# A graph-attention and neighbour-sum kernel: a reordered opening, 9 comparisons on ScalarE in place of 10, and TensorE's loops written out

**Trace summary.** How to read it: one execution, slowest core, us unless ns; L and a number is a source line. 1 busy time by engine, 2 the same in 40 slices (tenths; PEclk the granted TensorE clock), 3 DMA queues, 4 the chain that set the end, 5 groups by cost and what they waited for, 6 DMA issues and landing times.

```text
span 773.2 us, 17381 instructions
## 1 busy us (share of the span) xinstructions
PE 690.3 (89%) x7288; PEld 564.3 (73%) x7288; DVE 498.8 (65%) x797; ACT 565.6 (73%) x815; POOL 243.8 (32%) x253
## 2 busy tenths in 40 slices
PE   2637698699889999979999999999999999999994
PEld 2516698599789999969989999999995444454542
DVE  0548976987948889876979979988786211111102
ACT  1446999999999999988999999999932132222223
POOL 2229923223733652740544405305313000000000
PEclk9877899899989999989999999999999999999998
DMA  8970999921870790690296110001006103332001
GB/s 190 142 134 16 166 106 136 182 28 83 132 75 1 175 112 4 169 113 9 97 126 67 24 35 15 2 2 29 2 2 233 41 14 136 137 133 107 32 14 27
DMA packets 36082, 62.77 MB, mean 81 GB/s; under 512 B 4516, under 2 KB 26276, under 8 KB 34468
## 3 DMA queue, kind: packets, MB, share of 16 engines
q0 software_dynamic: 18432, 16.79, 23.7%
q1 hardware_dynamic: 17568, 44.84, 19.7%
q10 hardware_dynamic: 8, 0.07, 0.1%
HBM read 95.16 MB, written 16.84 MB: 145 GB/s over the span
## 4 chain that ended last, share of the span: by engine, by line
PE 49%; ACT 37%; issue 5%; POOL 3%; DMA 3%; DVE 2%; SPq 1%; ACTq 0%; DVEq 0%; POOLq 0%
ACT ring L679 36%; PE ps L604 15%; PE ps L559 13%; PE ps L570 12%; PE ps L586 6%; DMA ring<-in_L_gnn_x_dram 3%; POOL sums L319 2%; PE ps L594 2%; PE ps L518 1%; PE ps L512 1%; POOL sums L318 1%; DVE x2top L798 1%; POOL ring L319 0%; ACT sums L708 0%; PE ps L612 0%
## 5 line engine op out<-in xcount | busy, mean ns | idle before, releaser
L679 ACT ACTIVATE ring<-s_all,dbig 128x512 fp8e4<-128x512 f32 x643 | 466.5, 855 | 8.7 <-PE ps L559 8.2
L559 PE MATMUL ps<-parts,ring 128*128 128x132 f16 x4096 | 413.9, 224 | 29.6 <-ACT sums L708 13.0
L570 PE MATMUL ps<-parts,maskT 128*128 128x260 f16 (+1 forms) x2048 | 382.7, 268 | 0.0
L559 PEld LDWEIGHTS ps<-parts,ring 128*128 128x128 fp8e4 x4096 | 322.3, 98 | 57.0 <-issue 32.1
L913 DVE TENSOR_SCALAR ring<-s_all,dneg 128x512 uint8<-128x512 f32 x381 | 201.9, 622 | 51.2 <-PE ps L559 50.8
L892 DVE TENSOR_TENSOR ring<-ring,maskT 128x2048 int32<-128x2048 int32 x64 | 149.3, 2333 | 22.7 <-ACT ring L679 22.6
L570 PEld LDWEIGHTS ps<-parts,maskT 128*128 128x128 fp8e4 x2048 | 163.1, 98 | 0.0
L1020 DVE TENSOR_TENSOR sums<-ps,xs 128x512 f32<-128x512 f32 x8 | 5.5, 692 | 134.5 <-PE ps L594 134.5
L436 POOL DMA_DIRECT2D mask<-in_adj_dram x128 | 79.9, 698 | 36.5 <-DVE maskT L829 22.7
L604 PE MATMUL ps<-maskT,mask 128*128 128x512 fp8e4 x384 | 89.6, 387 | 0.0
L768 ACT ACTIVATE s_all<-ps,bias 128x512 f32<-128x512 f32 x48 | 33.0, 687 | 61.5 <-PE ps L586 61.5
(11 more groups left out here) (106 smaller groups left out, 391.9 us busy)
## 6 DMA issues: line engine op xcount, KB each, us to landing
mask<-in_adj_dram POOLq DMA_DIRECT2D x128, 128.0 KB, 18.4
mask_words<-maskT SPq DMA_DIRECT2D x6, 2048.0 KB, 7.5
s_all<-s_rows SPq DMA_DIRECT2D x8, 1024.0 KB, 13.7
maskT<-mask_words SPq DMA_DIRECT2D x4, 2048.0 KB, 9.1
ring<-mask_words SPq DMA_DIRECT2D x2, 2048.0 KB, 11.0
xs<-in_x_dram SPq DMA_DIRECT2D x4, 512.0 KB, 9.1
ring<-in_L_gnn_x_dram SPq DMA_DIRECT2D x4, 512.0 KB, 16.0
x_sums<-sums SPq DMA_DIRECT2D x8, 256.0 KB, 10.6
```

The costliest lines, as they stand in the source:

```text
L559: mm = pe.matmul(ps[:, bank, at:at + HB], ringf8[:, c % RING, h, cols, k], head_parts[:, c * K + k, h], start=(c == 0 and k == 0 and (h == ...
L570: mm = pe.matmul(ps[:, 2 * t + 1, HB:HB + width], maskTf8[:, par, c, cols, k], z_x2_part[:, c * K + k, r, 0:width], start=False, stop=done ...
L679: return act.activation(ringf8[:, c % RING, h, :, k], s_all[:, par, h, :], ACT.Relu, bias=dbig[:, c * K + k, h:h + 1], scale=STEP_GAIN, sa ...
```

**Old kernel.**

| what | value |
|---|---|
| median of 3 runs | 775.47 us (773.71 to 776.27) |
| profiled execution | 774.95 us, span 773.2 us |
| PE busy | 690.3 us (89% of the span) |
| ACT busy | 565.6 us (73%) |
| DVE busy | 498.8 us (65%) |
| POOL busy | 243.8 us (32%) |
| chain that ended last, by engine | PE 49%, ACT 37%, issue 5%, POOL 3% |
| chain that ended last, by line | ACT L679 36%; PE L604 15%, L559 13%, L570 12% |

**Task.**

```python
# x, x2: 4096 x 128; adj: 4096 x 4096 of 0 and 1; 4 heads of 32
hp = (x @ W).reshape(n, H, FH)
s = einsum('nhf,hf->hn', hp, a[:, :FH]);  d = einsum('nhf,hf->hn', hp, a[:, FH:])
e = leaky_relu(s[:, :, None] + d[:, None, :], 0.2)
attn = softmax(where(adj > 0, e, -inf), axis=2)
x = layernorm(x + elu(einsum('hij,jhf->ihf', attn, hp)))
out1 = three_layers(adj @ x  * (2 + eps1), W1, b1)
out2 = three_layers(adj @ x2 * (2 + eps2), W2, b2)
out = layernorm(x + concatenate((out1, out2), 1) @ Wm.T + bm)
```

**Modification.**

- The scores of the first chunk no longer go through DRAM: TensorE multiplies with a weight repeated in all 128 columns, which leaves them on every partition. The other chunks' scores still go through DRAM.
- Operands are made in four groups of 8 tiles, all heads at once, and not head by head over all 32 tiles; VectorE makes the product that GpSimd made. The first chunk starts on the first group, and the rest are made between its groups.
- `x2` is split into its parts during the first chunk. From the third group on its columns ride in the mask's product, and the first two groups' columns come at the chunk's end; the separate pass L531 is gone.
- ScalarE makes 9 of a group's 16 comparisons in place of 10; in the first chunk it makes 10.
- The transposed x lies in the second chunk's mask buffer, so that mask is loaded once the scores have been made.
- TensorE's loops over chunks and over the second stage's passes are written out in its program; the other engines keep theirs.

```diff
...
 PARTS = 3
-ACT_STEPS = 10
-ACT_FIRST = 9
-EARLY = 2
+GROUP = 8
+ACT_STEPS = 9
+ACT_FIRST = 10
+X2_FROM = 2
...
-            return len(steps) if c == 0 else ACT_FIRST if c < NC - K else ACT_STEPS
+            return len(steps) if c == 0 else ACT_FIRST
...
+            pool.wait_ge(top_ready, 1)
...
-            pool.wait_ge(vz_scaled, 1)
-            pool.wait_ge(pe_pro, 3 * NC)
-            for j in range(2 * H):
-                wait(pool, second_ready, j + 1 - PARTS)
-                operand(pool, j)
...
+            pool.wait_ge(s_row_sums, 2)
             load_chunk(1)
...
+            pe.wait_ge(w_src_ready, 1)
+            pe.wait_ge(xt_even, 2)
+            pe.wait_ge(xt_odd, 2)
+            for h in range(H):
+                last = pe.matmul(ps[:, h, :], w_src_all[:, h, :], xT[:, 0:CH], start=True, stop=True)
+            last.then_inc(s_first_sums, 1)
...
             pe.wait_ge(gin_w_landed, 16 * (2 * L + 6))
-            pe.wait_ge(act_pro, 2 * NC + 2)
+            pe.wait_ge(xw_ready, 5)
+            pe.wait_ge(ds_ready, 5)
             for j in range(2 * L + 2):
-                last = pe.transpose(ps[:, j // 4, (j % 4) * P:(j % 4 + 1) * P], wraw[:, j, :], ident[:])
-            last.then_inc(pe_pro, 1)
-            pe.wait_ge(act_pro, 3 * NC + 1)
-
-            def add_x2(par, t, c, k, start, stop):
+                last = pe.transpose(ps[:, 4 + j // 4, (j % 4) * P:(j % 4 + 1) * P], wraw[:, j, :], ident[:])
+            last.then_inc(wt_turned, 1)
+            pe.wait_ge(xw_ready, NC)
+            pe.wait_ge(ds_ready, NC)
+            for half in range(2):
+                if half == 1:
+                    pe.wait_ge(wt_ready, 1)
+                for g in range(half * 4, half * 4 + 4):
+                    last = pe.matmul(ps[0:H, g, :], wext[:, F + H:F + 2 * H], xT[:, g * CH:(g + 1) * CH],
+                                     start=True, stop=True)
+                last.then_inc(s_row_sums, 1)
+            pe.wait_ge(s_row_ready, 2)
...
-            wait_apart(pe, [(x2_second, 1)])
-            for t in range(K):
-                wait_apart(pe, [(turned, t + 1)])
-                for c in range(NC):
-                    for k in range(K):
-                        add_x2(0, t, c, k, c == 0 and k == 0, c == NC - 1 and k == K - 1)
-            pe.wait_ge(second_ready, 2 * H)
...
+                    if first and c % 2 == 0:
+                        pe.wait_ge(second_ready, c + 2)
+                    if first and c == X2_FROM:
+                        pe.wait_ge(x2_second, 1)
...
-                            width = H * G if first else H * G + F
+                            width = H * G if first and c < X2_FROM else H * G + F
...
                                 mm = pe.matmul(ps[:, 2 * t + 1, HB:HB + width],
...
+                        if done and first:
+                            for c2 in range(X2_FROM):
+                                for k in range(K):
+                                    mm = add_x2(par, t, c2, k, c2 == X2_FROM - 1 and k == K - 1)
+                        if done:
                             mm.then_inc(acc_done, 1)
 
-            attention_chunks(pe, attend)
+            for n in range(NC):
+                attend(n, n % 2)
...
-            with pe.Fori(0, (NC - 4) // 2) as i:
-                gather(i * 2 + 4, 0, gin_masks[0], (mask_landed[0], i * 16 + 16), layers(i * 2 + 3), 2)
-                gather(i * 2 + 5, 1, gin_masks[1], (mask_landed[1], i * 16 + 16), layers(i * 2 + 4), 2)
+            for p in range(4, NC):
+                gather(p, p % 2, gin_masks[p % 2], (mask_landed[p % 2], (p // 2 - 1) * 16), layers(p - 1), 2)
...
+            for g in range(0, NC, 2):
+                act.wait_ge(xt_turned, g + 1)
+                act.activation(xT[:, g * CH:(g + 1) * CH], ps[:, g, :], ACT.Copy).then_inc(xt_even, 1)
+            act.wait_ge(s_first_sums, 1)
+            act.activation(s_all[:, 0, :, :], ps[:, 0:H, :], ACT.Copy).then_inc(s_first, 1)
...
+            act.wait_ge(wt_turned, 1)
             act.activation(wt[:].rearrange("p l n -> p (l n)"),
-                           ps[:, 0:2, :].rearrange("p b n -> p (b n)"), ACT.Copy).then_inc(act_pro, 1)
...
-
-            act.wait_ge(x2_scale, 1)
-            act.activation(x2part[:, 0], x2raw, ACT.Copy, scale=x2top[:, 2:3]).then_inc(x2_first, 1)
-
-            for j in range(2 * H):
-                h, q = j // 2, j % 2
+            def first_parts(j):
+
                 act.wait_ge(den_cols, j + 1)
                 act.wait_ge(part_ready, j + 1)
-                act.activation(vz_part[:, :, 0, q, h, :], part[j % PARTS],
+                act.activation(group_parts[:, operand_tiles(j), 0, j % 2, :],
+                               part[j % PARTS].rearrange("p (t h) g -> p t (h g)", h=H),
                                ACT.Copy).then_inc(first_ready, 1)
...
+            def compare_first():
+
+                act.wait_ge(dbig_ready, 1)
+                act.wait_ge(s_first, 1)
+                for k, h in steps[0:4]:
+                    greater(0, 0, 0, k, h)
+                act.wait_ge(exp_ready, 1)
+                act.activation(vz[:, 0], ds[:, :, 0:H], ACT.Exp).then_inc(vz_ready, 1)
+                act.activation(vz[:, 1], ds[:, :, 0:H], ACT.Exp, scale=SLOPE).then_inc(vz_ready, 1)
+                act.wait_ge(exp_ready, 3)
+                act.activation(uw[:, 0], uw[:, 0], ACT.Exp).then_inc(uw_ready, 1)
+                act.activation(uw[:, 1], uw[:, 1], ACT.Exp, scale=-1.0).then_inc(uw_ready, 1)
+                for k, h in steps[4:10]:
+                    greater(0, 0, 0, k, h)
+                for half in range(2):
+                    act.wait_ge(s_row_sums, half + 1)
+                    act.activation(s_rows[:, half * 4 * CH:(half + 1) * 4 * CH],
+                                   ps[0:H, half * 4:(half + 1) * 4, :].rearrange("p b n -> p (b n)"),
+                                   ACT.Copy).then_inc(s_row_ready, 1)
+                    first_parts(half)
+                act.wait_ge(s_row_ready, 2)
+                act.dma_start(s_dram, s_rows).then_inc(s_stored, 16)
+                for k, h in steps[10:]:
+                    last = greater(0, 0, 0, k, h)
+                last.then_inc(act_steps, 1)
+                for c in range(1, NC):
+                    if c == 1:
+                        act.wait_ge(x2_scale, 1)
+                        act.wait_ge(s_stored, 16)
+                        act.activation(x2part[:, 0], x2raw, ACT.Copy, scale=x2top[:, 2:3]).then_inc(x2_first, 1)
+                    if c == 2:
+                        act.wait_ge(x2_second, 1)
+                    if 2 <= c < 5:
+                        first_parts(2 * c - 2)
+                        first_parts(2 * c - 1)
+                    wait(act, b_used, c + (1 - RING))
+                    for k, h in steps[:act_count(0, c)]:
+                        last = greater(0, 0, c, k, h)
+                    last.then_inc(act_steps, 1)
...
+            def product(j):
+
+                q = j % 2
+                if j >= PARTS:
+                    dve.wait_ge(second_ready, j + 1 - PARTS)
+                dve.tensor_copy(part[j % PARTS][:, :, FH], vz_den[:, q, operand_tiles(j), :].rearrange(
+                    "p t h -> p (t h)")).then_inc(den_cols, 1)
+                dve.tensor_tensor(part[j % PARTS][:, :, 0:FH],
+                                  xw[:, operand_tiles(j), :].rearrange("p t (h f) -> p (t h) f", h=H),
+                                  vz[:, q, operand_tiles(j), :].rearrange("p t h -> p (t h)").unsqueeze(2)
+                                  .to_broadcast([P, GROUP * H, FH]), ALU.mult).then_inc(part_ready, 1)
+
+            def second_parts(j):
 
                 dve.wait_ge(first_ready, j + 1)
-                dve.tensor_tensor(vz_part[:, :, 1, q, h, :], part[j % PARTS], vz_part[:, :, 0, q, h, :],
+                dve.tensor_tensor(group_parts[:, operand_tiles(j), 1, j % 2, :],
+                                  part[j % PARTS].rearrange("p (t h) g -> p t (h g)", h=H),
+                                  group_parts[:, operand_tiles(j), 0, j % 2, :],
                                   ALU.subtract).then_inc(second_ready, 1)
+
+            def open_stage():
+
+                for j in range(2):
+                    product(j)
+                for t in range(K):
+                    turn(0, 0, t)
+                for j in range(2):
+                    second_parts(j)
+                for j in range(2, 4):
+                    product(j)
+
+            def feed_first_chunk(c):
+
+                if c == 1:
+                    dve.wait_ge(x2_first, 1)
+                    dve.scalar_tensor_tensor(out=x2part[:, 1], in0=x2raw, scalar=x2top[:, 2:3],
+                                             in1=x2part[:, 0], op0=ALU.mult,
+                                             op1=ALU.subtract).then_inc(x2_second, 1)
+                if 2 <= c < 5:
+                    for j in (2 * c - 2, 2 * c - 1):
```

(130 more changed lines are left out.)

53 lines of the change are left out of this document (9 added, 44 removed).

**Effect.** Faster: a run takes 2.9% less time than it did.

The kernel before took 775.23 us (median of 4 runs, 773.71 to 776.27), the changed one 752.48 us (751.45 to 753.49). The ratio is 0.9708, with a 95% interval of 0.9686 to 0.9730: 22.75 us less. The profiled execution took 752.93 us, its span is 750.8 us.

What follows compares the result with a forecast made beforehand. It took TensorE and ScalarE as both full in undisturbed attention chunks, with VectorE near full. From 775.5 us it took 10 (opening), 3 (comparison) and 15 (loop gaps) to 747.5, predicting 748 us, 8 times in 10 between 736 and 762.

Steps and rivals of the forecast that it cites:

- Chunks, 18 us forecast: Eight attention chunks: 3 us from one comparison less on ScalarE plus 15 us from TensorE's written-out loop.
- TensorE's disturbed stretches: Attention: two stretches where TensorE idles 5.67 and 5.57 us, clock 0.95 and 0.94, some 3 us more each.
- gave the loop 15 us: Attention chunks: gaps taken for turns of TensorE's loop, which the written-out program lacks; gain 15 us.
- the comparison that ScalarE loses 3: Attention chunks: TensorE and ScalarE both full, so one comparison less on ScalarE brings 3 us in all.
- The 0.5 us that one comparison less was to bring in an undisturbed chunk: Attention chunks: one comparison less on ScalarE brings perhaps 0.5 us a chunk.
- Opening, 10 us forecast: Opening: ScalarE empties the first chunk at 137 to 138 us in place of 147.66; gain 10 us.
- TensorE's entry near 70 us: Opening: first group masked near 70 us, 18 us earlier; before, TensorE entered the attention at 88.68 us.
- the load that ScalarE's start hangs on: Opening: ScalarE compares from about 49 us, once second-stage weights are copied, after a load ending near 46.85 us.
- about 8 us of the earlier entry go back: Opening: x2's parts and three pairs of operand parts stand between ScalarE's comparisons, costing about 8 us.
- The strongest slower way: Chunks: VectorE, some 57 of 59 us busy, bounds all; seven chunks of 62.5 us, end about 782 us; slower 0.05.
- The second stage was left as it is: Second stage, after the attention: no change in time forecast.

**Why the prediction was right, and where its steps were not.**

The main cause of the 22.75 us: TensorE no longer stands still between the attention's chunks. Before, it paused 6.42 us ahead of the second chunk, 5.67 us ahead of the third and 4.94 us ahead of the fifth, and behind each of these pauses its clock was at 0.50, the lower of its two levels. In its timeline before, the last field of a row is the pause and what ended it:

```profile
148.14 0.60 PE L559 MATMUL ps<-parts,ring 128*128 128x132 f16 x4 [6.42 <-ACT sums L708]
...
214.78 0.60 PE L559 MATMUL ps<-parts,ring 128*128 128x132 f16 x4 [5.67 <-ACT sums L708]
...
341.99 0.60 PE L559 MATMUL ps<-parts,ring 128*128 128x132 f16 x4 [4.94 <-issue]
```

After, it is busy 60.00 of 60 us from the third chunk on, and every chunk from there takes 59.25 us. The kernel before with just two parts of the change, 9 comparisons on ScalarE and TensorE's loops written out, took 754.95 us against 774.02, 19.1 us less, though 5.01 us of the pause ahead of the second chunk stay in it. What the whole new opening adds is small and loosely known: 2.5 us by the times, 3.7 us by the gains, and nothing in the two traced executions (spans of 750.6 us without it and 750.8 us with it). The forecast of 748 us (736 to 762) holds with 752.48 us, but it split the chunks' gain wrongly between the loop and the comparison, and it priced the opening too high.

- Chunks, 18 us forecast: 15.2 us by the trace, 19.1 us with these two parts alone (5 of them by the first chunk's end). Right in sum, and that is luck: two errors cancel. The forecast took the gaps in both of TensorE's disturbed stretches for turns of its loop, gave the loop 15 us and the comparison that ScalarE loses 3. That step failed; measured one on top of the other, the comparison is worth 13.6 us and the loop 5.4. With 10 comparisons put back, and no loop in TensorE's program, a pause of 7.14 us stood ahead of the third chunk, ended by ScalarE's evacuation of PSUM. With the loops put back and 9 comparisons the third chunk took 59.26 us, no pause at all, and the fifth 71.41. So the pause ahead of the third chunk was ScalarE's lag, and only the one ahead of the fifth was the loop's.
- What the parts are worth by themselves: 9 comparisons alone took the kernel before from 774.02 to 760.38 us, 13.6 us, and put back to 10 they cost the changed kernel 7.5 us. The written-out loop is worth 5.4 us on top of 9 comparisons in the kernel before, and 12.6 us in the changed one, where the turn came with a second pause (3.54 us beside 5.06); why it did there is not shown. Before, the releaser could have told the two pauses apart: the 5.67 us were ended by ScalarE's evacuation, the other pause has "issue". The forecast rested on busy times and granted clocks, and read the two as alike.
- The 0.5 us that one comparison less was to bring in an undisturbed chunk: right. VectorE's evacuations lie 59.73 us apart before and 59.25 after.
- Opening, 10 us forecast: mis-sized. TensorE's entry near 70 us was right (71.14), and so was the load that ScalarE's start hangs on. But the first chunk ended 6.9 us earlier and not 10; 5 of those 6.9 come with 9 comparisons and no new opening (the first chunk ends at 144.18 us then), and the other 1.9 are lost again in the second chunk. The forecast let about 8 us of the earlier entry go back, for work that stands between ScalarE's comparisons. It put at nothing that the columns of x2, 19.0 us of TensorE ahead of the attention before, now run inside the first chunk. TensorE enters 17.5 us earlier, is busy 64.62 us in place of 48.59 until the chunk's end, and ends it at 141.63 us, where it was 141.73 before. What came earlier is ScalarE's evacuation, 140.08 us in place of 147.53. ScalarE has little room, either: from 49.00 us it has next to no idle time until that evacuation, with 104 comparisons (75.5 us) where the run without the new opening has 97 (70.4 us), and with the score rows (3.7 us) beside them. The start was the lever: with the weights no longer waiting for biases and eps, ScalarE and TensorE both began 11.1 us earlier and the kernel took 740.36 us, 12.1 us less.
- The strongest slower way, VectorE as the new bound: it did not come. VectorE was busy 55.80 of 60 us, and once TensorE was in the attention it waited for VectorE's masking three times only, all in the first two chunks (1.26, 3.63 and 2.70 us).
- The second stage was left as it is: 0.3 us.

What a turn of TensorE's loop is: with the loops put back the turn's pauses have no engine and no load as their releaser. That label alone proves little: before, the 5.79 us ahead of the attention have "issue", too, though VectorE's first masking ended at 88.42 us, 0.26 us before TensorE began. At the turn, however, nothing was outstanding: the last evacuations ended 4.4 us before TensorE began, and its second pause stands between two matmuls without a wait in the program. The Trainium skill says in "Runtime: NRT & Kernel Launch", Instruction fetch mechanics, that instructions are fetched ahead in order by DMA and that a taken branch out of the fetched window stalls until its target has been loaded. The traces agree in the place: in the attention, pauses of more than 1.2 us with nothing outstanding come at the turn alone. Shorter ones with no releaser stand elsewhere, and without a loop, too (1.19 us in the run with the loops written out, 0.97 us in the changed kernel). Whether traffic on the DMA engines lengthens the turn is not settled: its pauses were 8.6 us with these engines at 0.95 of their time and 4.9 us with them at 0.19, but 4.96 us in the kernel before with 9 comparisons, with them at 0.89. That the pauses are this fetch, and what they consist of, is argued from these runs and not shown by a record.

**What to carry to other kernels.**

Two pauses of the same length in a table of windows can be a lag of another engine and a turn of a loop, so read what ended each one before you price it, and where the profile names nothing, look at what the engine's program waits for. An engine that evacuates in its own order, behind work made ahead, needs a lead; one comparison in ten less on it was worth 13.6 us where the forecast had 3, since each pause that goes also takes the lower clock behind it away. When a start is moved forward, list what each engine must now do behind it, TensorE as well, and look for the load that holds the start: one semaphore for loads that are needed now and loads that are needed last costs the difference.

**What the runs showed of the hardware.**

- A turn of TensorE's loop whose body holds 1,536 matmuls cost 6.6, 7.2 and 12.2 us of a chunk in three runs; entering that loop cost nothing (59.26 us for the chunk). The second stage's loop, with 96 matmul records for each of its two passes, shows no pause at its turn, between the sixth and the seventh pass: the chain of the run with loops put back goes on without a break.

```profile
697.41 1.78 PE ps L616 x16
699.20 0.44 PE ps L634 x4
699.63 3.61 PE ps L626 x16
```

- At a granted clock of 1.00 and with no gap, a chunk's 512 matmuls of 132 columns and 256 of 260 take 59.25 us: 134,144 columns, so 2.26 in a nanosecond, where the clock's upper level is 2.4 GHz.
